# Attention on one Trainium2 chip: low parts and row sums in groups of eight steps

### What does this kernel compute?

```python
xn = layernorm(x)                                   # (4, 4096, 1024)
q, k, v = split(xn @ qkv_w.T + qkv_b)               # 16 heads of 64
attn = softmax(q @ k.T * 64 ** -0.5)
a = (attn @ v) @ proj_w.T + proj_b
idx = top_k(xn[:, 0] @ Wr + br, 2)                  # two experts for each sequence
h = gelu(xn @ W1[idx] + b1[idx])
f = sum(h @ W2[idx] + b2[idx]) / 2
out = x + a + f
```

### What was edited?

The group that the low parts and row sums are done for goes from 4 steps to 8, and the rings of `phi` and `plo` from 8 to 16 buffers. The new buffers take the place of the second expert's first-layer weights, which are now loaded once attention has ended; the first expert's are loaded ahead of it as before.

```diff
--- before.py
+++ after.py
@@ -25,10 +25,10 @@
 NS = H * NQB * NKP
 SPH = NQB * NKP
 NBLK = H * NQB
-G = 4
+G = 8
 LA = 3
 LB = 4
-PRING = 8
+PRING = 16
 XRING = 4
 NPC = 64
 
@@ -212,8 +212,8 @@
         vh = [sb(f"vh{i}", 16 + 32 * i, [128, 32, 128], BF) for i in range(2)]
         p32 = [sb(f"p32{i}", o, [128, 1024], F32) for i, o in enumerate((24, 28, 56, 196))]
         ysb = [sb(f"ysb{i}", 60 + 2 * i, [128, 512], F32) for i in range(2)]
-        phi = [sb(f"phi{i}", 128 + 2 * i, [128, 1024], BF) for i in range(PRING)]
-        plo = [sb(f"plo{i}", 144 + 2 * i, [128, 1024], BF) for i in range(PRING)]
+        phi = [sb(f"phi{i}", (128 if i < 8 else 80 - 16) + 2 * i, [128, 1024], BF) for i in range(PRING)]
+        plo = [sb(f"plo{i}", (144 if i < 8 else 112 - 16) + 2 * i, [128, 1024], BF) for i in range(PRING)]
         csb = [sb(f"csb{i}", 160 + 2 * i, [128, 512], F32) for i in range(2)]
         rzb = sb("rzb", 164, [128, NQ], F32)
         ob = [sb(f"ob{i}", 172 + 8 * i, [128, NQ], F32) for i in range(2)]
@@ -485,8 +485,8 @@
             def layer1(m):
                 u, d = divmod(m, DC)
                 k = u // 4
-                if m == 0:
-                    tensor.wait_ge(s_w1, 64)
+                if m in (0, 32):
+                    tensor.wait_ge(s_w1, 32 * (k + 1))
                 if 1 <= m <= 4:
                     tensor.wait_ge(s_p32, NS)
                 if 5 <= m <= 6:
@@ -1223,9 +1223,8 @@
             for j in range(2):
                 sync.wait_ge(s_est[j], 32 * 20)
                 sync.wait_ge(s_xst[j], 64)
-            for k in range(2):
-                sync.dma_start(out=w1h[k][:], in_=WH_s[k]).then_inc(s_w1, 16)
-                sync.dma_start(out=w1l[k][:], in_=WL_s[k]).then_inc(s_w1, 16)
+            sync.dma_start(out=w1h[0][:], in_=WH_s[0]).then_inc(s_w1, 16)
+            sync.dma_start(out=w1l[0][:], in_=WL_s[0]).then_inc(s_w1, 16)
             def st_zp(n):
                 h, qb = divmod(n, NQB)
                 sync.wait_ge(s_cs, n + 1)
@@ -1264,6 +1263,8 @@
                 if n == NBLK - 1:
                     sync.wait_ge(s_BC, NS // G)
                     ld_xc(1)
+                    sync.dma_start(out=w1h[1][:], in_=WH_s[1]).then_inc(s_w1, 16)
+                    sync.dma_start(out=w1l[1][:], in_=WL_s[1]).then_inc(s_w1, 16)
                 if n % 8 == 7:
                     z_round(n // 8)
 
```

### What did one profiled run look like?

One profiled execution on the slowest core, in us unless ns is written; L12 is line 12 of the kernel. 1 busy time (PEld: TensorE's weight loads), 2 busy tenths in 40 slices (PEclk: granted clock), 3 DMA queues, 4 the chain that ended last, 5 costly groups with the idle time before them and its releaser, 6 DMA issues.

```text
span 3634.4 us, 55882 instructions; the slowest of 8 cores (3616.8 to 3634.4 us)
## 1 busy us (share of the span) xinstructions
PE 3556.4 (98%) x20072; PEld 1510.3 (42%) x20072; DVE 2163.4 (60%) x2305; ACT 1856.8 (51%) x1928; POOL 163.5 (4%) x141
## 2 busy tenths in 40 slices
PE   7999999999999999999999999999999899999999
PEld 3444444444443343443434434344344344444444
DVE  5443344443899999899999999999995111000000
ACT  3222122222888888888888888888885122000000
POOL 1222121110000000000000000000000000000000
PEclk9999999999999999999999999999999899999999
DMA  8466555655112102111121021210201643522310
GB/s 233 120 178 186 165 150 163 177 159 156 48 36 49 48 1 49 48 30 42 26 49 48 2 59 36 49 48 2 57 27 37 197 139 116 180 60 80 104 35 30
DMA packets 133182, 310.61 MB, mean 85 GB/s; under 512 B 24472, under 2 KB 73624, under 8 KB 117808
## 3 DMA queue, kind: packets, MB, share of 16 engines
q1 hardware_dynamic: 128176, 290.22, 28.1%
q0 software_dynamic: 4736, 16.80, 1.8%
HBM read 201.43 MB, written 105.54 MB: 84 GB/s over the span
## 4 chain that ended last, share of the span: by engine, by line
PE 95%; DMA 2%; DVE 1%; issue 1%; ACT 1%; SPq 0%; DVEq 0%; ACTq 0%
PE ps_s L437 13%; PE ps_s L438 12%; PE ps_a L456 12%; PE ps_a L471 7%; PE ps_c L479 7%; PE ps_s L410 3%; PE ps_s L412 3%; PE ps_s L411 3%; PE ps_s L406 2%; PE ps_s L407 2%; PE ps_s L408 2%; PE ps_s L525 2%; PE ps_s L527 2%; PE ps_s L526 2%; PE ps_s L503 1%; PE ps_s L505 1%
## 5 line engine op out<-in xcount | busy, mean ns | idle before, releaser
L947 DVE TENSOR_TENSOR plo<-p,phi 128x1024 bf16<-128x1024 f32 x1024 | 1229.2, 1223 | 99.9 <-ACT p L654 31.5
L654 ACT ACTIVATE p<-ps_s,nsh 128x1024 f32<-128x1024 f32 x1024 | 1127.2, 1116 | 268.1 <-PE ps_s L438 246.5
L437 PE MATMUL ps_s<-qab,kst 128*128 128x512 bf16 x2048 | 779.4, 381 | 12.9 <-ACT p L654 12.8
L438 PE MATMUL ps_s<-qcd,kst 128*128 128x512 bf16 x2048 | 777.0, 379 | 0.0
L456 PE MATMUL ps_a<-phi,vh 128*128 128x512 bf16 x2048 | 609.4, 379 | 5.4 <-DVE phi L954 5.4
L954 DVE CAST phi<-p 128x1024 bf16<-128x1024 f32 x640 | 441.0, 689 | 63.5 <-ACT p L654 61.9
L650 ACT ACTIVATE phi<-ps_s,nsh 128x1024 bf16<-128x1024 f32 x384 | 428.3, 1115 | 34.3 <-PE ps_s L438 34.2
L437 PEld LDWEIGHTS ps_s<-qab,kst 128*128 128x128 bf16 x2048 | 198.7, 97 | 367.7 <-issue 169.6
L456 PEld LDWEIGHTS ps_a<-phi,vh 128*128 128x128 bf16 x2048 | 200.0, 98 | 249.2 <-issue 9.7
L438 PEld LDWEIGHTS ps_s<-qcd,kst 128*128 128x128 bf16 x2048 | 200.3, 98 | 189.7 <-issue 0.7
L471 PE MATMUL ps_a<-plo,vh 128*64 128x512 bf16 x2048 | 270.0, 385 | 0.0
(11 more groups left out here) (240 smaller groups left out, 4333.1 us busy)
## 6 DMA issues: line engine op xcount, KB each, us to landing
xn<-xN SPq DMA_DIRECT2D x32, 512.0 KB, 10.5
xt<-xT SPq DMA_DIRECT2D x16, 1024.0 KB, 15.1
V_s<-vt SPq DMA_DIRECT2D x16, 1024.0 KB, 5.3
vh<-V_s SPq DMA_DIRECT2D x16, 1024.0 KB, 12.6
wst<-wblk SPq DMA_DIRECT2D x24, 512.0 KB, 9.9
WH_s<-eoh SPq DMA_DIRECT2D x40, 256.0 KB, 4.5
WL_s<-eol SPq DMA_DIRECT2D x40, 256.0 KB, 5.2
KH_s<-ehi SPq DMA_DIRECT2D x64, 128.0 KB, 6.6
```

What stands on the lines that cost most here:

```text
L437: tensor.matmul(dst, kk, qab[h % 2][:, qb * 512:(qb + 1) * 512], start=True, stop=False)
L438: op = tensor.matmul(dst, kk, qcd[h % 2][:, qb * 512:(qb + 1) * 512], start=False, stop=True)
L654: scalar.activation(out=p32[i % XRING][:], in_=ps_s[i % 2][:], func=AF.Exp, scale=0.125, bias=shift).then_inc(s_p32, 1)
L947: vector.tensor_tensor(out=plo[i % PRING][:], in0=p32[i % XRING][:], in1=phi[i % PRING][:], op=ALU.subtract).then_inc(s_plo, 1)
```

### How fast was the old version?

| | before |
|---|---|
| median of three runs | 3629.5 us |
| profiled execution, its time | 3635.89 us |
| profiled execution, span of the slowest core | 3634.4 us |
| TensorE busy | 3556.4 us (98%) |
| VectorE busy | 2163.4 us (60%) |
| ScalarE busy | 1856.8 us (51%) |
| TensorE's share of the chain of waits | 95% |
| TensorE's waits for `p` and `phi`, from 1,000 to 2,600 us | 15.1 us |
| longest wait behind attention: DMA of `xcl`, at 2833.09 us | 36.55 us |

### What was predicted before the run?

The prediction took TensorE to bound attention. From 3629.5 us it took off 44 us for fewer shape changes and added 102 us of waits for step 6's double pass: about 3688 us, between 3650 and 3715.

### Did it help?

The kernel now needs 2.2% more time.

| | before | after |
|---|---|---|
| median | 3629.5 us (5 runs) | 3708.75 us (5 runs) |
| ratio, 95% interval | | 1.0218 (1.0203 to 1.0232) |
| profiled execution, its time | 3635.89 us | 3707.73 us |
| span of its slowest core | 3634.4 us | 3705.8 us |
| TensorE busy | 3556.4 us (98%) | 3535.0 us (95%) |

The change made the kernel 79 us slower, over 2%.

The account below looks back on a forecast made before the run.

Parts of the forecast that it names:

- Fewer changes of matmul shape: In attention, 128 groups fewer, each saving TensorE 0.34 us of changes of matmul shape: about 44 us less.
- Step 6 stands bare: In attention, scores(8) waits for ScalarE's second pass of step 6, about 0.8 us in every eight steps: 102 us more.
- ScalarE has caught up by the burst's end: In attention, four ScalarE passes cover the burst behind scores(3), about 3.7 us, and ScalarE has caught up by its end.
- VectorE does not bind: In attention, VectorE needs about 13.2 us for eight steps, in some 15 us, so it should not bind.
- The weights behind attention: Loading the second expert's weights behind attention adds 4 MB of transfers while the queue is free: 0 to 5 us.
- The sum: Whole kernel: 3629.5 - 44 + 102 = about 3688 us.
- Within 2%: Whole kernel: time within 2% of the kernel before, chance 0.77.
- slower by over 2%: Whole kernel: slower than the kernel before by over 2%, chance 0.20.
- The strongest way to the other side: In attention, ScalarE's double pass is hidden after all and only the saving is left: about 3586 us.

### Why was the prediction right on the sign and the mechanism, and 21 us short?

The main cause of the slower time is one wait of TensorE's. In steps 2, 3 and 6 of every eight ScalarE makes the exponentials twice, which takes it 3.31 us from the first score matmul of the step to the end of `p`, while TensorE needs that `p` two steps, 2.59 us, after the same matmul. With groups of four, a burst of low parts and sums stood behind steps 3 and 7 and covered all three; with groups of eight only the one behind step 3 is left, and the scores of step 8 come 0.80 to 0.85 us late, 128 times. TensorE's waits for `p` rose from 12.8 to 95.9 us. Only the group size matters: with groups of four, and the rings and weights as changed, the kernel took 3631.8 us against 3631.0 us. And in the kernel before, one double pass moved from a covered step to an uncovered one gave the same stop and 3732.4 us.

Point by point:

- *Fewer changes of matmul shape save 0.34 us for each group that goes, 44 us.* Right: 0.32 us in eight steps, 41 us.
- *Step 6 stands bare, and TensorE stands for 0.8 us in every eight steps, 102 us.* Right in place and mechanism; 0.80 to 0.85 us, about 106 us.
- *ScalarE has caught up by the burst's end, and VectorE does not bind.* Both held for the changed kernel: at one place of the trace ScalarE ended its last pass beside the burst at 2007.24 us, and the burst ended at 2008.37; with VectorE's cast of step 4 cut the time stayed at 3708 us. But the reason given for VectorE, 13.2 us of work in 15 us, was thin. VectorE idles behind the burst until `p` of step 4 comes. With step 6's own high-part pass cut to 64 of its 1,024 columns it became the limit at once in every second group of eight, and of the 79 us only 45 came back.
- *The weights behind attention cost 0 to 5 us.* Nothing was seen: 868.2 us before, 867.5 us after, for all that follows attention.
- *The sum, 3688 us; measured, 3708.75 us.* The step that failed is the sum's list of stops. It had the scores and the double passes only, and left out ScalarE's copies of the sums. The burst behind step 7 had covered one of these too, the copy of the half sums (0.59 us, once in sixteen steps). Without that burst the copy holds the next `p`, and the scores of step 10 are 0.18 us late: 12 us. It does not come from ScalarE's being late out of step 6, for with that pass cut the scores of step 10 were 0.30 us late; with the copy put four steps later they were on time. Together with 4 us more for the wait itself, 3 us of smaller saving and some 3 us at seven places, one in each pair of heads but the first, where VectorE has long operations (the two groups of eight there take 2.9 us more than their neighbours, before 2.4), that is the gap.
- *Within 2%, with a chance of 0.77; slower by over 2%, 0.20.* The less likely one came: the ratio is 1.0218 (1.0203 to 1.0232). The time lies inside the stated range, near its upper end, and the 21 us that the sum lacked are what carried it over the 2%.
- *The strongest way to the other side: 3586 us, only the saving is left.* Not so, and no cut that was made reached it. With step 6's pass and VectorE's cast of step 4 both cut, neither the stop behind step 6 nor VectorE's was left, and the kernel took 3634.3 and 3635.8 us, against 3630.3 to 3631.7 us before. The copy's 0.30 us in every sixteen steps and the long operations of VectorE and ScalarE once in each pair of heads took what the saving gave; whether another order of that work would give it back was not run.

The Trainium skill, ScalarE: Activation LUTs, in What ACT_TABLE_LOAD costs, gives 280 ns + 0.833 ns for each element for an activation whose bias is a column of one value per partition, as here, and an overlap of 93 ns between two. By that, an estimate for 1,024 elements is 1.13 us for one and 1.04 us from one to the next; the trace before has 1.11 and 1.02 us, and agrees within 2%.

### What carries over to other kernels?

Work that looks like pure overhead on the bottleneck engine can be what covers another engine's longest latency. Before work is put together in larger portions, list for each step what each consumer waits for and how far back that lies, and look which of those distances had a portion of that work in between. And count the small jobs of the helper engines (copies, evacuations) in that list: they are free where the helper has slack, and the same job is a stop where it comes late. And an engine that has work for nearly 90% of the period, as VectorE here, stays off the path only as long as the pause in its work is shorter than the rest of the period.

### What was not expected of the hardware?

The cost of a change of matmul shape could be read to 0.1 us and did not depend on the length of the run between two changes. A burst of 16 slots of low parts and sums after the change is 3.69 us from its first matmul to the next score matmul (2004.61 to 2008.30), one of 8 slots before it 1.96 us (2008.61 to 2010.57): 8 more slots at 0.216 us are 1.73 us, and 1.96 + 1.73 = 3.69. The Trainium skill, TensorEngine Tiling (Array Packing), in Key Properties, says that a change of tiling mode drains the engine. The trace agrees that a change costs time, 0.32 us for the three of a group; a drain as such no row shows. The idle time that the profile shows for TensorE is smaller than what is lost: 0.69 us are shown in front of scores(8), and it starts 0.85 us late, since the record of the matmul ahead of it runs on for its modelled end.
